# Second experts in four pieces of four tiles, three of them between the last slots of the second context attention

**Trace summary.** One profiled execution on the slowest core, in us unless ns is written; L12 is line 12 of the kernel. 1 busy time (PEld: TensorE's weight loads), 2 busy tenths in 40 slices (PEclk: granted clock), 3 DMA queues, 4 the chain that ended last, 5 costly groups with the idle time before them and its releaser, 6 DMA issues.

```text
span 2368.8 us, 37759 instructions
## 1 busy us (share of the span) xinstructions
PE 2103.1 (89%) x13655; PEld 1671.4 (71%) x13669; DVE 1295.4 (55%) x3333; ACT 1062.5 (45%) x2367; POOL 822.0 (35%) x836
## 2 busy tenths in 40 slices
PE   7899999899999978999999999969999778888764
PEld 6688888687877866877777888756555366666542
DVE  2454445544455456545456411356777676777655
ACT  3332333444444424444534222146666547777632
POOL 1753444334343322134441135264535231322100
PEclk9899999899999998999999999979999789999986
DMA  3302102012012012011110012033324210000001
GB/s 125 135 32 67 45 32 76 19 41 65 28 45 65 19 36 72 25 53 37 41 48 25 32 40 80 1 56 55 62 44 63 94 33 28 15 19 6 1 10 71
DMA packets 57879, 109.04 MB, mean 46 GB/s; under 512 B 7136, under 2 KB 35040, under 8 KB 54112
## 3 DMA queue, kind: packets, MB, share of 16 engines
q1 hardware_dynamic: 57696, 106.63, 15.8%
HBM read 86.10 MB, written 4.26 MB: 38 GB/s over the span
## 4 chain that ended last, share of the span: by engine, by line
PE 40%; DVE 10%; issue 7%; ACT 4%; POOL 2%; DMA 1%; SPq 1%; ACTq 0%; DVEq 0%; POOLq 0%
PE PS L1293 17%; PE PS L1790 3%; PE PS L1886 3%; PE PS L1309 2%; DVE st L191 2%; ACT xP L2551 1%; DVE aM L2026 1%; PE PS L1854 1%; PE PS L956 1%; PE PS L1874 1%; PE PS L968 1%; DVE PS L2673 1%; PE PS L1841 1%; ACT xN L240 1%; PE PS L1897 1%
## 5 line engine op out<-in xcount | busy, mean ns | idle before, releaser
L1293 PE MATMUL PS<-WH,bXH 128*128 128x512 f32 x640 | 258.4, 404 | 0.0
L1293 PE MATMUL PS<-WH,bXL 128*128 128x512 f32 x640 | 250.2, 391 | 0.0
L1293 PE MATMUL PS<-WL,bXH 128*128 128x512 f32 x640 | 250.2, 391 | 0.0
L2026 DVE TENSOR_REDUCE aM<-PS 128x4 f32<-128x1024 f32 x128 | 153.8, 1221 | 55.2 <-PE PS L1854 54.0
L384 PE MATMUL PS<-aXH,QKH 128*128 128x512 f32 x384 | 157.4, 410 | 15.6 <-ACT sq L597 7.8
L1595 POOL TENSOR_TENSOR WL<-sg,WH 128x512 fp32r<-128x512 f32 x80 | 102.0, 1306 | 181.7 <-ACT WH L1409 181.7
L1590 POOL TENSOR_TENSOR mixed<-mixed,s 128x256 f32<-128x256 f32 x112 | 82.5, 740 | 233.9 <-DVE s L1491 233.8
L384 PE MATMUL PS<-aXL,QKH 128*128 128x512 f32 x384 | 152.7, 398 | 0.0
L384 PE MATMUL PS<-aXH,QKL 128*128 128x512 f32 x384 | 152.7, 398 | 0.0
L1965 ACT ACTIVATE aPT<-PS 128x1024 f32<-128x1024 f32 x128 | 128.8, 1024 | 50.3 <-PE PS L1874 49.4
L684 DVE TENSOR_TENSOR qkL<-PS,qkH 128x512 fp32r<-128x512 f32 x96 | 65.9, 690 | 142.7 <-ACT qkH L561 142.7
(11 more groups left out here) (395 smaller groups left out, 6048.2 us busy)
## 6 DMA issues: line engine op xcount, KB each, us to landing
sg<-in_gu SPq DMA_DIRECT2D x16, 1024.0 KB, 4.9
gQK<-in_Wqk SPq DMA_DIRECT2D x16, 768.0 KB, 6.2
gC<-in_Wc SPq DMA_DIRECT2D x16, 512.0 KB, 6.9
lgB<-gate_sums SPq DMA_DIRECT2D x32, 256.0 KB, 4.5
aqs<-aQH SPq DMA_DIRECT2D x64, 128.0 KB, 4.3
xN<-in_xT SPq DMA_DIRECT2D x4, 1024.0 KB, 12.0
xN<-in_x SPq DMA_DIRECT2D x4, 1024.0 KB, 7.5
cst<-in_cT SPq DMA_DIRECT2D x8, 512.0 KB, 3.8
```

The lines of the kernel that those rows point to most:

```text
L1293: mm = e.matmul(PS[:, b, :], x[:, kc, c:c + 128], y[:, kc, :], start=kc == 0 and n == 0, stop=kc == KC - 1 and n == 2)
L2026: e.tensor_reduce(M[j % 2][:, :, :].rearrange("x q (h c) -> x h q c", h=2)[:, :, :, i], PS[:, b:b + 2, :].rearrange("p h (q k) -> p h q k" ...
```

**Timings so far.**

| | before |
|---|---|
| median time, us | 2366.31 |
| span of the profiled execution, us | 2368.8 |
| that execution's own time against the median | 2.5 us above (span) |
| PE busy | 2103.1 us, 89% |
| DVE busy | 1295.4 us, 55% |
| ACT busy | 1062.5 us, 45% |
| POOL busy | 822.0 us, 35% |

**Reference program.**

```python
x = _layernorm(x + _L1_xattn_ref(x, ctx_2048, mask, wq, bq, wk, bk, wv, bv, wo, bo), axis=-1)
x = _layernorm(x + _L1_ffn_ref(x, router_w, down_w, up_w), axis=-1)

# _L1_xattn_ref: 8 sequences of 256 tokens, 16 heads of 32, keys and values from the context
q = _w8a8_linear(x, wq, bq);  k = cond @ wk.T + bk;  v = cond @ wv.T + bv
o = softmax(q k^T * inv_sqrt_d + mask) v
return _w8a8_linear(o, wo, bo)

# _L1_ffn_ref: 8 experts, hidden width 16 each, the two best are kept per token
weights = softmax(einsum('bth,eh->bte', x, router_w))
gate = weights * topk_mask(weights, 2)
a = silu(einsum('bth,eih->beti', x, down_w))
out = einsum('beth,bte->bth', einsum('beti,ehi->beth', a, up_w), gate)
```

**Patch.**

`cross1` becomes a stage that yields after each slot, and `experts1` becomes a stage of 37 ticks, numbered 50 to 86 like the slots. Slot by slot, every engine does its part of `cross1` and then that of the experts; after slot 74 the experts go on alone. A piece of four tiles takes twelve ticks, from 55, 60, 65 and 75 on. Each piece has its own routing. SiLU is made with Tanh instead of the Silu function, with the factor one half in the matrix `R8`. The norm of tiles 8 to 11 moves from slots 62 to 69 to slots 59 to 62; the norm of tiles 12 to 15 now stands in slot 74 and is applied by DVE. There is one buffer of each kind, in place of two or four. The load of the experts' weights moves ahead, to slot 50.

```diff
-        if j % 2 and j < 7:
-            for i, what in zip((22, 23, 26, 29), ("n1", "n2", "n3", "n4")):
+        if j % 2:
+            for i, what in zip({5: (19, 20, 21, 22), 7: (18, 18, 18, 18)}.get(j, (22, 23, 26, 29)), ("n1", "n2", "n3", "n4")):
                 put(base + i, 3, what, j)
...
-    norms[7] = Norm(K, range(12, 16), True)
...
+    norms = {j: Norm(K, tiles, False) for j, tiles in spans.items()}
...
 def experts1(K):
...
+    pieces = [range(0, 4), range(4, 8), range(8, 12), range(12, 16)]
+    starts = [55, 60, 65, 75]
+    P, first, last = len(pieces), 50, starts[-1] + 12
...
+    norms = [Norm(K, tiles, True, space=1) for tiles in pieces]
...
+    def steps(tick):
+        for p in range(P):
+            if 0 <= tick - starts[p] < 12:
+                yield p, tick - starts[p]
...
         order += [(X, 163 - 76)]
-        order += [(i, 1) for i in range(4, 7)]
+        order += [(4, 1), (5, K.own_slots - K.first_slot)]
+        for slot in range(K.own_slots, K.past_slots):
+            order += [(5, 1), (6, 1)]
+        order += [(6, e1.ticks - (K.past_slots - K.own_slots))]
```

More of the change, by code:

```diff
@@ new lines, in cross1 @@
+    W = Places(K, 0)
+    P = W("xP", [128, 2, 2, 2, 256])
+    V = W("xV", [128, 2, 2, 512])
+    PT = [W("xPT0", [128, 4, 2, 256])]
+    at_context = W.at - K.floor
+    cst = [W(f"xst{i}", [128, KC, 256]) for i in range(2)]
+    bvB, boB = W("bvB", [128, 512]), W("boB", [128, 512])
+    mk = [W("xmk0", [128, 2, 256])]
+    bq, bk = W("bq", [128, 4]), W("bk", [128, 4])
+    at_weights = W.at - K.floor
+    WKH, WKL = W("xWKH", [128, KC, 512], F32R), W("xWKL", [128, KC, 512], F32R)
+    WVH, WVL = W("xWVH", [128, KC, 512], F32R), W("xWVL", [128, KC, 512], F32R)
@@ new lines, in cross1 @@
+    qw, ow = W("qw", [128, KC, 512], BF16), W("ow", [128, KC, 512], BF16)
+    at_split = W.at - K.floor
+    XH = [W(f"xXH{i}", [128, KC, 256], F32R) for i in range(2)]
+    XL = [W(f"xXL{i}", [128, KC, 256], F32R) for i in range(2)]
+    KH = [W(f"xKH{i}", [128, 4, 256], F32R) for i in range(2)]
+    KL = [W(f"xKL{i}", [128, 4, 256], F32R) for i in range(2)]
+    QF = W("xQF", [128, 4, 256])
+    QH = [W(f"xQH{i}", [128, 4, 256], F32R) for i in range(2)]
+    QL = [W(f"xQL{i}", [128, 4, 256], F32R) for i in range(2)]
@@ new lines, in cross1 @@
+    PT.append(W("xPT1", [128, 4, 2, 256]))
+    mk.append(W("xmk1", [128, 2, 256]))
+    M = [W(f"xM{i}", [128, 2, 16]) for i in range(2)]
+    den = [W(f"xden{i}", [128, 2, 16, 1]) for i in range(2)]
+    rc = W("xrc", [128, 2, 16, 1])
+    nT = W("xnT", [128, 4, 256])
+    oN = W("xoN", [128, 2, 512])
+    qr = [W(f"qtmp{i}", [128, 512]) for i in range(6)]
+    qxT, oT = W("qxT", [128, KC, 256], BF16), W("oT", [128, 2, KC, 128], BF16)
+    soB = W("soB", [128, 512])
+    bqs = W("bqs", [128, 4])
@@ L2263, in cross1 @@
             put(base + 15 + 2 * i, 9, "out_end", j, i)
-        if j % 2 and j < 7:
-            for i, what in zip((22, 23, 26, 29), ("n1", "n2", "n3", "n4")):
+        if j % 2:
+            for i, what in zip({5: (19, 20, 21, 22), 7: (18, 18, 18, 18)}.get(j, (22, 23, 26, 29)), ("n1", "n2", "n3", "n4")):
                 put(base + i, 3, what, j)
-    plan = [what for slot in sorted(at) for _, _, what in sorted(at[slot], key=lambda x: x[:2])]
+    first, last = min(at), max(at) + 1
+    plan = [[what for _, _, what in sorted(at.get(slot, ()), key=lambda x: x[:2])] for slot in range(first, last)]
     in_w, in_v, in_q, in_o = K.dma("dma_first"), K.dma("dma_v_weights"), K.dma("dma_xwq"), K.dma("dma_xwo", 4)
@@ L2497, in scalar @@
+            yield
     def scalar(e):
@@ new lines, in gpsimd @@
+        for slot in plan:
+            for what, j, i in slot:
+                y = j % 2
+                if what == "context" and j >= 2:
+                    e.wait_ge(*x_hi.upto(j + 1))
+                    e.tensor_tensor(XL[y][:, :, :], cst[y][:, :, :], XH[y][:, :, :].bitcast(F32),
+                                    ALU.subtract).then_inc(x_lo.sem, 1)
+                elif what == "mask":
+                    e.wait_ge(*in_mk[y].upto(j // 2 + 1))
+                    e.tensor_scalar(mk[y][:, :, :], mk[y][:, :, :], -1.0, None, ALU.mult).then_inc(mk_neg.sem, 1)
+                elif what == "round":
+                    e.wait_ge(*r_max.upto(j + 1))
+                    for a in (0, 1):
+                        if j:
+                            e.wait_ge(*q_turn.upto(2 * j - 1 + a))
+                        e.tensor_scalar(qr[4 + a][:, :], xN[:, 2 * j + a, :], sr[:, a:a + 1], MAGIC, ALU.mult,
+                                        ALU.add).then_inc(r_rnd.sem, 1)
+                elif what == "bias":
+                    for a in (0, 1):
+                        e.wait_ge(*r_rnd.upto(2 * j + a + 1))
+                        if j == 0:
+                            e.wait_ge(*in_b.upto(4))
+                        e.tensor_tensor(xN[:, 2 * j + a, :], xN[:, 2 * j + a, :], boB[:, :], ALU.add).then_inc(r_bias.sem, 1)
+                elif what == "round_o":
+                    e.wait_ge(*ro_max.upto(j + 1))
+                    for a in (0, 1):
+                        if j:
+                            e.wait_ge(*o_turn.upto(2 * j - 1 + a))
+                        elif a == 0:
+                            e.wait_ge(*w_mm.upto(8))
+                        e.tensor_scalar(qr[2 + a][:, :], oN[:, a, :], sr[:, 2 + a:3 + a], MAGIC, ALU.mult,
+                                        ALU.add).then_inc(ro_rnd.sem, 1)
+                elif what == "out_end":
+                    e.wait_ge(*o_dq.upto(2 * j + i + 1))
+                    e.wait_ge(*r_bias.upto(2 * j + i + 1))
+                    e.tensor_tensor(xN[:, 2 * j + i, :], oN[:, i, :], xN[:, 2 * j + i, :], ALU.add).then_inc(o_add.sem, 1)
+            yield
@@ L2808, in cross1 @@
     K.next_load, K.next_split = next_load, next_split
-    K.ends = (o_mm.upto(2 * J), q_turned.upto(2 * J), o_turned.upto(2 * J), o_dq.upto(2 * J), o_add.upto(2 * J),
-              f_out.upto(8 * J), a_out.upto(4 * J))
-    return tensor, scalar, vector, gpsimd, sync
+    K.first_slot, K.past_slots = first, last
+    K.at_context, K.at_weights, K.at_split = at_context, at_weights, at_split
+    K.context_read, K.keys_made, K.values_made = (x_hi.upto(J), x_lo.upto(J - 2)), k_mm.upto(4 * J), v_mm.upto(2 * J)
@@ L2814, in experts1 @@
+    return Stage(last - first, banks, tensor, scalar, vector, gpsimd, sync)
 def experts1(K):
     nc, d, PS, xN, idF, out = K.nc, K.d, K.PS, K.xN, K.idF, K.out
-    ends, came = K.ends, list(K.tx)
-    with ExitStack() as ph:
-        W = K.tensors(ph)
-        XH, XL = W("fXH", [128, KC, 2048], F32R), W("fXL", [128, KC, 2048], F32R)
-        wst, ust = W("fst", [128, KC, 136]), W("ust", [128, 512])
-        WH, WL = W("fWH", [128, KC, 136], F32R), W("fWL", [128, KC, 136], F32R)
-        UH, UL = W("UH", [128, 512], F32R), W("UL", [128, 512], F32R)
-        R8 = W("R8", [8, 128])
-        gt, pq = W("gt", [128, NT, 8]), W("fpq", [128, NT, 8])
-        rm, v8 = W("frm", [128, NT, 1]), W("fv8", [128, NT, 8])
-        lT = [W(f"flT{i}", [8, 512]) for i in range(2)]
-        gT = W("gT", [8, NP, 512])
-        gB = [W(f"gB{i}", [128, 512]) for i in range(2)]
-        ha = W("ha", [128, NP, 512])
-        aH = [W(f"aH{i}", [128, 512], F32R) for i in range(2)]
-        aL = [W(f"aL{i}", [128, 512], F32R) for i in range(2)]
@@ L2842, in experts1 @@
-    s_mm, s_mul = K.flag("pe_gate_sums", NP), K.flag("dve_gates", NP)
-    a_hi, a_lo = K.flag("act_turned_hi", NP), K.flag("dve_turned_lo", NP)
-    o_mm, o_add = K.flag("pe_out", NT), K.flag("dve_out_added", NT)
-    stored = K.dma("dma_stored", NP)
-    R = K.rooms
-    R.take("bl")
-    turn = lambda p: [R.use(("turn", p, kc), 1, x_lo.upto(4 * p + kc + 1)) for kc in range(KC)]
-    turn(0)
-    for p in range(NP):
-        if p + 1 < NP:
-            turn(p + 1)
-        R.use(("logits", p), 1, l_out.upto(p + 1))
-        R.use(("hidden", p), 1, h_out.upto(p + 1))
@@ new lines, in experts1, with banks @@
+    o_mm, o_add = K.flag("pe_coef", NT), K.flag("dve_out_added", NT)
+    stored = K.dma("dma_stored", P)
+    for t in range(NT):
+        K.tx[t] = (o_add.upto(t + 1),)
+    norms = [Norm(K, tiles, True, space=1) for tiles in pieces]
+    R, rooms = K.rooms, K.rooms.of
+    def steps(tick):
+        for p in range(P):
+            if 0 <= tick - starts[p] < 12:
+                yield p, tick - starts[p]
+    def banks():
+        for tick in range(first, last):
+            for p, r in steps(tick):
+                if r in (0, 1):
+                    for kc in (2 * r, 2 * r + 1):
+                        R.use(("f_turn", p, kc), 1, x_lo.upto(4 * p + kc + 1))
+                elif r == 2:
+                    R.use(("f_logits", p), 1, l_out.upto(p + 1))
+                elif r == 3:
+                    R.use(("f_logits_turned", p), 1, g_in.upto(p + 1))
+                    R.use(("f_hidden", p), 1, h_out.upto(p + 1))
+                elif r == 6:
```

(238 more changed lines are left out.)

1101 lines of the change are left out of this document (433 added, 668 removed).

**Forecast.** The prediction took the experts' last 108 us, run alone with no engine full, as the stretch to shorten, with DVE limiting the tail slots afterwards: 2366 - 55 + 10 + 25 + 4 = 2350 us, range 2334 to 2361 us.

**Outcome.** The edit cost 0.77% of the run time.

| | before | after |
|---|---|---|
| median time, us | 2366.45 | 2386.69 (2383.95 to 2390.1, 4 runs) |
| ratio to before | | 1.0077, 95% interval 1.0065 to 1.0088 |
| span of the profiled execution, us | 2368.8 | 2385.7 |
| PE busy | 2103.1 us, 89% | 2105.7 us, 88% |
| DVE busy | 1295.4 us, 55% | 1303.1 us, 55% |

A forecast was written before the change was run, and what follows sets the result against it.

The forecast's parts named there:

- only the last piece runs alone, which removes 55 us: Experts' stretch after the last output projection, 108 us: only the last piece's chain, estimated at 53 us, stays; 55 us saved.
- the 4 us for the third piece's norm: Behind the slots: the third piece's norm delays the fourth piece by some 4 us more.
- The parts that the last piece was priced from: Last piece: norm 8, turning and logits 8, hidden 3, routing and weighting 12, up projection 5, norm 8 or 9, end 6.
- I take 10 us more: Slots 55 to 64: PE has some 14 us free in 50, one and a half pieces add 22; 10 us added.
- 25 us more: Tail slots 65 to 74, about 20 us long: they receive the rest, two pieces' worth of DVE; 25 us added.
- the strongest way to the other side: Fixed-order programs: 36 inserted steps' waits hold back attention, 1.5 us each, 54 us, giving 2367 us; slower by over 0.2%: 0.06.
- DVE becomes the limit in the tail: Tail slots 65 to 74: DVE, already near three quarters busy, limits once two pieces' worth of its work is added.
- a quarter of the old stage plus small repeated instructions: Each four-tile piece: about 14 us of PE, 13 of DVE, 8 of ACT; repeated routing instructions bring DVE nearer 15.

**Why the prediction was wrong.**

The prediction was 2350 us, range 2334 to 2361, 16 us faster; the kernel takes 2386.7 us and is 20 us slower. (A slot is a step of the attention's plan, a tick the same step for the experts; a piece is four of the 16 tiles.)

**The main cause of the outcome:** the experts' pieces, put between the slots of the attention, delay it by 63 us and take only 46 us off the end. These are the rows of before, of the changed kernel and of the changed kernel without the pieces' waits, each from 2196 us to the attention's last output projection (stretch, length, busy us of PE, PE weight loads, DVE, ACT, POOL, then granted clock, DMA share, GB/s):

```profile
2196.00:2261.00 65.00, 43.42 (x401) 29.66 (x404) 38.91 (x135) 37.84 (x114) 10.75 (x11) 0.87 0.00 1
2196.00:2324.00 128.00, 85.42 (x562) 52.48 (x555) 71.03 (x253) 53.84 (x139) 9.09 (x9) 0.81 0.04 17
2196.00:2297.00 101.00, 79.72 (x578) 52.58 (x582) 74.18 (x260) 52.88 (x142) 15.89 (x15) 0.88 0.03 12
```

With the sum of PE's list of waits over the same stretches, the delay is accounted for on PE:

| | PE busy, us | PE waits, us | delay against before, us |
|---|---|---|---|
| before | 43.4 | 21.5 | |
| changed kernel | 85.4 | 42.7 | 63.0 |
| changed kernel without the pieces' waits | 79.7 | 21.2 | 35.9 |

The 63 us are 42 us more of work on PE and 21 us more of waiting. The 21.5 us in which PE stood still before were, in sum, not filled at all. Even without the pieces' waits PE stands still for as long as before, all the work that is put in comes on top, and the delay is that work alone. With the same instructions in the same places, but reading fixed tiles and one PSUM bank of their own, so that the first three pieces wait for no other engine (their norms excepted; their result is left out), the kernel took 2357.6 us in place of 2386.7. So the waits cost 27 of the 63 us: 21 of standing still, and 6 by which PE is busy longer, with a mean granted clock of 0.81 in place of 0.88. They arise where the steps of a piece wait on one another from engine to engine, and every engine works through its program in fixed order, so the attention's next steps wait behind them. A chain from the changed kernel shows one such wait from the inside:

```profile
2308.54 2.48 DVE st L191 x4
...
2313.02 0.65 DVE fpq L3046 x5
...
2313.81 0.75 DVE xoN L2710
...
2317.66 2.21 ACT xN L240 x3
2319.87 0.48 ACT gT L2994
...
2320.49 2.06 PE PS L2948 x2
```

At 2308 us, the statistics of the second piece, the choice of the two best for the third, a step of the attention's output (`xoN`), the application of the second piece's norm and the copy of the third piece's gates follow one another through DVE and ACT; only then does PE spread the gates, and the attention's last output projection, at 2323.7 us, stands in PE's program behind that. By the Trainium skill, page "PSUM — Partial Sum Buffer", section "Engine vs sequencer instructions", the queues of the scalar, vector and general engines are "strict FIFO" and matmuls start in program order; the trace agrees, with 6.0 and 5.4 us as the longest waits of PE for the experts' gates while the attention stood behind.

**The step "only the last piece runs alone, which removes 55 us" nearly held in size.** With the 4 us for the third piece's norm the prediction had 51 us net; measured are 46.1 us (62.0 us behind the last output projection in place of 108.1). The parts that the last piece was priced from add up to 50 or 51 us, not to the 53 that were used. And it did not run quite alone: behind the last output projection the third piece still had its up projection (2.91 us on PE, from 2325.05 us) and its norm, whose application held ACT for 2.92 us ahead of the last high parts of the fourth.

**The step that failed is "I take 10 us more" for slots 55 to 64 and "25 us more" for the tail slots 65 to 74.** The sum of 35 us was made of busy time and free room only, and took it that PE's free time would hide part of the work. Measured are 63.0 us: 29 by the last values' product in slot 65 and 34 from there to the last output projection. The work without the waits delays by 36 us, which is the size of the two terms by luck: nothing was hidden. The missing 27 us are the waits, and they had no term in the sum. The prediction had named them as the strongest way to the other side, at 54 us for 36 steps, and given slower 6 in 100; the size was too high and the chance too low. Its time for that case, 2367 us, set the 54 us against the 55 us gained and left out the 35 us of work; on top of the forecast of 2350 they make 2404 us, and the measured time lies between.

**The step "DVE becomes the limit in the tail" was wrong.** DVE was busy for 39.6 of 67 us from 2257 to 2324, and waited for ACT and PE in much of the rest; with the waits gone it was busy for 30.5 of the last 40 us, and PE for 34.7.

**What the prediction did not see at all: the pieces' own form and distance.** It priced a piece by a quarter of the old stage plus small repeated instructions. With all four pieces behind the slots, five ticks apart, the kernel takes 2385.3 us: 122.4 us behind the last output projection in place of 108.1. With none, one, two or three pieces between the slots it takes 2385.3, 2389.4, 2382.3 and 2386.7 us, so at this distance the slots hide nothing, and what is left against the kernel before is about these 14 us. At a distance of five ticks the norm of one piece comes ahead of the next piece's choice of experts on DVE, and its application ahead of the gates' copy on ACT. One tick closer, all four behind the slots, the kernel takes 2366.6 us, 19 us less, level with before (ratio 0.9996, 0.9986 to 1.0006), with the same four routings and single buffers. The waits of PE for the gates fell with it from 32.6 to 10.8 us; the norm was not moved by itself, so how much of the 19 us is its place is not shown. Three pieces between the slots at four ticks take 2378.4 us, 12 us more than all four behind them, and the last output projection starts at 2323.4 us, no earlier than with five ticks.

The Trainium skill says on the page "Perfetto Trace Analysis", section "Optimization Strategy", that regimes with different most-contended engines may gain from being interleaved. Here PE was busy for 43.4 of the 65 us before the last output projection and DVE for 38.9, and the experts added work to both; no kernel with its waits in place gained from the interleaving. Only the one without the pieces' waits was faster than the kernel before, 2357.6 against 2368.5 us.

**What stays open.** Which of the pieces' waits make up the 27 us is not shown, as all were taken away at once. The chain above is one of them and not the whole: with four ticks between the pieces PE's waits for the gates in the slots fell from 16.0 to 1.2 us, and the attention ended no earlier. Kept waits with less work were not tried, nor was a lag of one slot between the engines' steps of a piece. The change from Silu to Tanh was not tried by itself.

**What to carry to other kernels.**

Interleaving a second chain into a fixed program costs its waits as well as its work: for each inserted step ask which engine it waits for and what of the first chain stands behind it, and put the wait's length in the sum, not only the free room of the engines. Add up busy time and waits of the first chain's limiting engine before and after: here they gave the delay to within 1 us. Before anything is interleaved, time the pieced form by itself: here that alone was 17 us slower, and one number, the distance between pieces, gave it back. Free time on an engine (here a third of PE's) does not hide a chain when that time is itself waiting for other engines in a fixed order.

**What the runs showed of the hardware.**

TensorE's granted clock was lower after PE had done little. The same twelve matmuls (the logits of one piece, 512 columns each) took 2.90 us inside the slots, at 2225 us, where the granted clock was 1.00, and 5.29 us for the last piece, at 2348 us, where it was 0.50; that is a factor of 1.8, near the ratio of the two levels, 2.4 and 1.2 GHz. In the 13 us before the latter PE was busy for 3.8 us. Twelve more matmuls of 512 columns, the hidden layer of the same piece, came 1.3 us behind them and took 2.99 us, at 1.00 again. The rows in the chain of waits of the kernel after, and then the stretches in which they fall:

```profile
2224.87 2.90 PE PS L2922 x12
...
2348.14 5.29 PE PS L2922 x12
...
2354.74 2.99 PE PS L2934 x12
```

```profile
2224.80:2227.80 3.00, 3.00 (x18) 1.33 (x15) 0.01 (x1) 0.38 (x1) 1.06 (x1) 1.00 0.00 0
...
2335.00:2348.00 13.00, 3.76 (x15) 2.81 (x14) 9.08 (x28) 5.08 (x8) 0.00 (x0) 0.50 0.08 33
2350.00:2352.00 2.00, 2.00 (x7) 0.57 (x5) 0.00 (x0) 0.00 (x0) 0.00 (x0) 0.50 0.00 0
2354.00:2356.00 2.00, 1.65 (x10) 1.43 (x11) 0.59 (x3) 0.00 (x0) 0.00 (x0) 1.00 0.00 0
```

So here a stretch with little to do on PE was dear twice: the chain waited, and the first matmuls behind it stood on the chain at the lower clock, for 2.4 us more.
